# GpSimd's indirect transfers: 12 unpaced scatters and two per scan step, and returning rows that wait for the step's product

## The diff under test

The unpaced lead of scatters goes from 32 to 12; from then on each scan step's product releases two scatters, where it released one. A return (`rows_back`) also waits for the product of the step in which it is issued.

```diff
-        SCATTER_LEAD = 32
+        SCATTER_LEAD = 12
+        SCATTERS_PER_STEP = 2
...
-                    if SCATTER_LEAD + t < 4 * Q:
+                    first = SCATTER_LEAD + SCATTERS_PER_STEP * t
+                    if first < 4 * Q:
                         pool.wait_ge(sem("product"), turn)
-                        scatter(SCATTER_LEAD + t)
+                        for i in range(first, min(first + SCATTERS_PER_STEP, 4 * Q)):
+                            scatter(i)
                     j = SLOT_AT.get(t - 1)
                     if j is not None and 3 <= j:
+                        pool.wait_ge(sem("product"), turn)
                         rows_back(j - 3)
```

## What the kernel has to compute

```python
s = state @ A_bar + b_t                      # 512 steps in the reference's scan
s = _layernorm(s, ln_st_g, ln_st_b)
...
topw, topi = jax.lax.top_k(logits, K)        # K = 2 of E = 8 experts
h = _gelu(jnp.einsum('bsd,edh->ebsh', xn, ew1) + eb1[:, None, None, :])
eo = jnp.einsum('ebsh,ehd->ebsd', h, ew2) + eb2[:, None, None, :]
moe_out = jnp.einsum('ebsd,bse->bsd', eo, w_dense)
...
x = x + s * g
```

## Where the time went without the edit

| | |
|---|---|
| Median of 3 runs | 411.56 us (410.63 to 414.22) |
| The profiled execution | 412.8 us, span 410.9 us |
| PE busy | 336.3 us (82%) |
| DVE busy | 293.9 us (72%) |
| ACT busy | 173.7 us (42%) |
| POOL busy | 176.8 us (43%) |
| Scatters (L1622) | x64, 62.8 us, 90.7 to 180.6 us |
| Returns (L1636) | x78, 75.4 us, 164.3 to 329.2 us |

### Its profile

One profiled execution on the slowest core, in us unless ns is written; L12 is line 12 of the kernel. 1 busy time (PEld: TensorE's weight loads), 2 busy tenths in 40 slices (PEclk: granted clock), 3 DMA queues, 4 the chain that ended last, 5 costly groups with the idle time before them and its releaser, 6 DMA issues.

```text
span 410.9 us, 11511 instructions
## 1 busy us (share of the span) xinstructions
PE 336.3 (82%) x3980; PEld 248.6 (60%) x3980; DVE 293.9 (72%) x1348; ACT 173.7 (42%) x501; POOL 176.8 (43%) x240
## 2 busy tenths in 40 slices
PE   1877979959999878779989998898999897677660
PEld 0767966749545566667867886776677534343440
DVE  3886566996666767648857665678998669989960
ACT  1142891500132235347646667468877430321100
POOL 7060000217777777777535554334545311112120
PEclk9995995955999989989989999889999899968855
DMA  8369950002411315657646667936664050000011
GB/s 273 83 165 186 187 78 0 2 3 103 146 53 54 112 65 170 205 197 237 226 158 210 236 223 256 313 123 207 206 218 180 29 215 27 28 26 28 27 38 43
DMA packets 44156, 54.78 MB, mean 133 GB/s; under 512 B 6840, under 2 KB 28767, under 8 KB 44095
## 3 DMA queue, kind: packets, MB, share of 16 engines
q1 hardware_dynamic: 38975, 42.52, 35.5%
q0 software_dynamic: 4544, 9.39, 7.1%
q10 hardware_dynamic: 576, 2.10, 1.4%
HBM read 14.15 MB, written 16.63 MB: 75 GB/s over the span
## 4 chain that ended last, share of the span: by engine, by line
PE 53%; DVE 26%; issue 6%; ACT 4%; DMA 4%; POOL 3%; SPq 1%; POOLq 0%; DVEq 0%; ACTq 0%
PE bank L1086 10%; PE bank L1444 9%; PE bank L1454 7%; PE bank L1459 4%; DVE sqj L973 3%; DVE xpad L1255 2%; DVE wT L987 2%; PE bank L1407 2%; PE bank L459 2%; PE bank L1414 2%; PE bank L1437 2%; PE bank L419 2%; POOL sorted_rows L1622 2%; PE bank L1422 2%; PE bank L1429 2%
## 5 line engine op out<-in xcount | busy, mean ns | idle before, releaser
L1636 POOL DMA_INDIRECT token_rows<-rows_out,token_rows_i x78 | 75.4, 967 | 75.7 <-ACT rows_out L1557 51.0
L1086 PE MATMUL bank<-Mrep,wT 32*32 32x64 f32 x2368 | 66.5, 228 | 23.3 <-DVE wT L987 23.1
L1086 PEld LDWEIGHTS bank<-Mrep,wT 32*32 32x32 f32 x2368 | 42.2, 108 | 64.7 <-issue 62.3
L1622 POOL DMA_INDIRECT sorted_rows<-late,slots x64 | 62.8, 981 | 27.5 <-issue 17.3
L1550 ACT ACTIVATE desk<-bank,record 128x128 f32<-128x128 f32 x156 | 48.8, 365 | 43.1 <-PE bank L1444 41.4
L1444 PE MATMUL bank<-desk,record 128*128 128x128 f32 x312 | 58.8, 314 | 2.0 <-DMA record<-experts 2.0
L999 DVE SCALAR_TENSOR_TENSOR ring<-bank,Rho,Dv 128x64 f32<-128x64 f32 x112 | 31.7, 283 | 40.0 <-PE bank L1086 37.6
L1454 PE MATMUL bank<-record,desk 128*128 128x129 f32 x312 | 50.5, 286 | 0.0
L1444 PEld LDWEIGHTS bank<-desk,record 128*128 128x128 f32 x312 | 43.3, 201 | 9.6 <-DMA record<-experts 2.1
L1454 PEld LDWEIGHTS bank<-record,desk 128*128 128x128 f32 x312 | 43.5, 202 | 0.1
L1542 ACT ACTIVATE desk<-bank,cols 128x128 f32<-128x128 f32 x78 | 35.9, 461 | 2.6 <-PE bank L1437 2.6
(11 more groups left out here) (320 smaller groups left out, 617.5 us busy)
## 6 DMA issues: line engine op xcount, KB each, us to landing
record<-experts SPq DMA_DIRECT2D x78, 290.5 KB, 3.2
sorted_rows<-zero_rows SPq DMA_DIRECT2D x2, 2515.5 KB, 27.8
desk<-sorted_rows SPq DMA_DIRECT2D x26, 193.5 KB
pulls<-token_rows SPq DMA_DIRECT2D x8, 516.0 KB, 5.4
X<-in_L_attn_x ACTq DMA_DIRECT2D x4, 512.0 KB, 6.4
out<-xT SPq DMA_DIRECT2D x8, 256.0 KB, 2.1
token_rows<-rows_out,token_rows_i POOLq DMA_INDIRECT x78
experts<-in_L_ffn_ew SPq DMA_DIRECT2D x1, 1024.0 KB, 6.6
```

The lines of the kernel that those rows point to most:

```text
L1086: t = pe.matmul(psY[q], wT[q, 32 * c:32 * c + 32], Mrep[q, c, :], start=(c == 0), stop=(c == 1))
L1622: pool.indirect_dma_start(sorted_rows[h], bass.IndirectOffsetOnAxis(ap=slots[:, j, q:q + 1], axis=0), sort_rows[:, q, :], None)\
L1636: pool.indirect_dma_start(token_rows[h], bass.IndirectOffsetOnAxis(ap=token_rows_i[:, g:g + 1], axis=0), rows_out[:, g % OUT_PLACES, :], N ...
```

## Timing with the edit

Run time went up by 0.95%.

The changed kernel takes 416.94 us (median of 13 runs, 415.43 to 418.67) against 413.59 us for the kernel before beside it (13 runs, 409.78 to 415.59). The ratio is 1.0095, with a 95% interval of 1.0065 to 1.0126: slower by about one per cent, 3.4 us by the medians and 3.9 us by the ratio.

The account below looks back on a forecast made before the run. GpSimd was taken as the limit where the change acts: later returns hold up ScalarE's copies, a loss of 0.3 to 3.8 us, 2.4 us in the middle. The forecast time was 413.9 us, range 410.8 to 417.2.

Parts of the forecast that it names:

- The new pace of the scatters holds nothing back: GpSimd's scatters: twelve leading ones done by about 106 us, then two per step; first half of sorted rows ready as before.
- The returns' product wait costs nearly nothing: Later returns on GpSimd: the copy they await ends about when the awaited product does, so the wait costs nearly nothing.
- First return from 164.3 to 170.6 us, second from 166.8 to 174.4, good again by the seventh: GpSimd around step 24: five more scatters delay the first return, six the second; delay made good by the seventh, 180.9 us.
- Sixth copy about 174, seventh about 177.4 us: ScalarE's copies into five outgoing places: waiting for landings moves the sixth from 168.0 and the seventh from 169.9 us.
- From the seventh copy to the thirteenth 8.6 to 12 us, so 2.4 us lost in the middle: ScalarE's copies: unwaited, this stretch takes 8.6 us, up to 12 if TensorE cannot run ahead; loss 0.3 to 3.8 us.
- The way to the other side: Returns not interleaved with scatters land in 2.3 us rather than up to 4, last waits vanish, time ends at 409.5 us.

## Looking back

### Why the prediction was right in its mechanism and too low in its size

Two kinds of indirect transfer share GpSimd: the scatters, which sort the tokens' rows by expert, and the returns, which send a finished tile of 128 rows back to its tokens. ScalarE copies each finished tile into one of five outgoing places (`rows_out`), and its copy into a place waits until the return that last read this place has landed: the sixth copy waits for the first return.

The main cause of the loss is the order of GpSimd's work around scan step 24, where the returns begin. GpSimd is full there, 1.26 us for each indirect transfer, and pulling the last scatters forward puts five more of them ahead of the first returned tile and six ahead of the second. With the lead, the pace and the wait of the change all kept and only the last eight scatters put back to one per step, the kernel took 1.0016 of the time before (0.9979 to 1.0053), against 1.0095 (1.0065 to 1.0126) for the whole change.

- **"The new pace of the scatters holds nothing back": right.** Twelve scatters ahead and two per step left GpSimd without idle time but for one wait of 1.07 us at the first step. With lead and pace kept and the old order restored the ratio was 1.0016.
- **"The returns' product wait costs nearly nothing": right.** That wait alone, added to the kernel before, gave 0.9996 (0.9961 to 1.0032); leaving it out of the change still gave 1.0074 (1.0038 to 1.0111).
- **"First return from 164.3 to 170.6 us, second from 166.8 to 174.4, good again by the seventh": right.** They started at 171.43, 175.22 and 181.73 us (the seventh at 180.89 before).
- **"Sixth copy about 174, seventh about 177.4 us": right**, at 174.16 and 177.82 us.
- **"From the seventh copy to the thirteenth 8.6 to 12 us, so 2.4 us lost in the middle": the step that was mis-sized.** These six tiles took 15.9 us before, and the forecast let the rest of the delay be made good among them: 0.3 to 3.8 us lost (the middle of which is 2.05 us, not 2.4). The kernel lost 3.4 us by the medians, 3.9 by the ratio. Neither bound has a term for a lower clock of TensorE. In the run with the scatters as changed and the returns without the product wait, TensorE stood 4.80 us for the late copies, its granted clock was then 0.54 from 174 to 182 us, a tile's first-layer products took 1.22 us instead of 0.71, and seventh to thirteenth copy took 13.4 us. In the run of the whole change with SyncE's loads of sorted rows issued two weight fetches later it took 12.9 us, at a granted clock of 0.50 from 174 to 182 us. These two executions lost 3.9 and 3.5 us to the one of before between step 0 and step 40. That the low clock is what lengthened the stretch is read from these rows; no run changed the clock alone.
- The profiled execution of the change itself took 10.7 us there, at a clock of 0.90, and was quicker than every timed run of that kernel (412.86 us against 415.43 to 418.67). That the timed runs of the change went the slower way fits their times and the two other traces; no trace of one of them shows it.
- **The starting point was low by luck of the draw.** The forecast of 413.9 us was added to a median of 3 runs, 411.56 us; 13 runs of the same kernel gave 413.59. Of the 3.0 us between 413.9 and the measured 416.94 us, 2.0 are this starting point and 1.0 is the loss that was put too low.
- **A second route was not seen at all.** GpSimd's row numbers also came later (one set at 177.47 us where it had been 171.54), SyncE's load of sorted rows waits for them, and fetches of expert weights queue behind that load. It hid behind the first route: with the row loads moved two fetches later and five places the ratio was still 1.0108 (1.0062 to 1.0154), so nothing shows that this route made the loss larger than forecast. Eight places instead of five gave only 1.0041 (1.0001 to 1.0081), as TensorE then waited 7.7 us for weights; eight places with the row loads moved gave 0.9976 (0.9937 to 1.0014). What these two edits would have given the kernel before was not measured, so they do not divide the loss between the routes.
- **The way to the other side, returns that land sooner when no scatters stand between them, came in part and was too small.** The sixth copy came 2.7 us after its return began (171.43 to 174.16 us), the seventh 2.6 us after (175.22 to 177.82), where before it had been 3.7 and 3.1 us (164.26 to 168.01, 166.78 to 169.89). About one microsecond was gained on the first and half of one on the second, too little against seven and eight us of later start.

The Trainium skill, on the page Perfetto Trace Analysis (section DMA Instruction — SWDGE (GPSIMD)), says that the profile ends a DMA instruction of GpSimd when its descriptors are written and not when the data has moved. The trace agrees: the first return's row ends at 172.38 us, 1.8 us before the copy that waited for its landing starts.

### What to carry to other kernels

On an engine that is full, a change of pace is a change of order: count what stands ahead of the first item that someone waits for, and price the wait by the ring of buffers behind it. On such an engine, work that is pulled forward but needed late delays what stands behind it by its whole sum: here five scatters at 1.26 us, needed only for the second half of the tiles, held the first return for 6.3 of the 7.2 us by which it came later, and the next copies needed that return. A wait that is relieved shows the next one in the same queue, so both consumers of a late engine should be looked up before a buffer is enlarged.

### What the runs showed of the hardware

A stop of TensorE can cost more than its length. After 4.80 us without work, the first-layer products of three tiles ran at 1.22 us instead of 0.71, and the granted clock was 0.54 from 174 to 182 us, close to the lower of its two levels (1.2 and 2.4 GHz). It does not always: after a stop of 2.10 us, in another execution, the same products ran at 0.71 us. The Trainium skill, on the page TensorE: Matmul & The Clock Gate (Part 1), says that the throttled state is the default and that activity releases it. The granted clock of the first run agrees: with TensorE busy throughout it was 0.82 from 182 to 190 us and 1.00 from 190 to 204 us.

Where these half-speed stretches fall differs between executions in which TensorE has the same work: twelve keep-warm products (their only use is to keep TensorE busy) took 3.77 us in one and 5.28 us in another. One profile of each kernel is therefore no measure of a difference of one per cent on this kernel: the two spans were 410.9 and 411.1 us while the timed ratio was 1.0095.
